# Fourteen table loads on three semaphores, reordered by first use

**Profile.** One profiled execution on the slowest core, in us unless ns is written; L12 is line 12 of the kernel. 1 busy time (PEld: TensorE's weight loads), 2 busy tenths in 40 slices (PEclk: granted clock), 3 DMA queues, 4 the chain that ended last, 5 costly groups with the idle time before them and its releaser, 6 DMA issues. The chain is left out here.

```text
span 3624.1 us, 81697 instructions
## 1 busy us (share of the span) xinstructions
PE 3101.4 (86%) x21332; PEld 2233.6 (62%) x21333; DVE 2056.1 (57%) x6931; ACT 1819.0 (50%) x5051; POOL 1241.0 (34%) x1756
## 2 busy tenths in 40 slices
PE   5997698989899899889888989888894149999998
PEld 5886355656565555556555555555552138888887
DVE  4774466665666666556665566656662654444443
ACT  1110466666666666666666666666662013333332
POOL 6850343433343334334343333334331102222222
PEclk9999799998998999989998899989995569999999
DMA  9981323232223223222322223222222204434342
GB/s 214 255 204 44 70 68 72 70 74 64 69 73 73 66 64 78 67 69 66 74 67 72 61 66 75 73 69 66 74 56 76 73 25 113 118 110 117 111 115 68
DMA packets 264749, 311.70 MB, mean 86 GB/s; under 512 B 27506, under 2 KB 221198, under 8 KB 263398
## 3 DMA queue, kind: packets, MB, share of 16 engines
q1 hardware_dynamic: 239430, 265.73, 29.7%
q0 software_dynamic: 22720, 41.32, 4.2%
q10 hardware_dynamic: 2256, 1.64, 0.2%
HBM read 225.83 MB, written 84.26 MB: 86 GB/s over the span
## 5 line engine op out<-in xcount | busy, mean ns | idle before, releaser
L872 DVE TENSOR_REDUCE neg_max<-psS 91x1 f32<-91x273 f32 x2304 | 876.6, 431 | 469.2 <-PE psS L577 330.2
L745 ACT ACTIVATE Pr<-psE 91x273 f32<-91x273 f32 x2304 | 793.7, 398 | 418.6 <-PE psE L587 358.1
L577 PE MATMUL psS<-Ks,Qs 96*91 96x273 bf16 x2304 | 572.0, 312 | 172.8 <-DVE neg_max L872 157.1
L587 PE MATMUL psE<-Qs,Ks 104*91 104x273 bf16 x2304 | 536.1, 306 | 7.6 <-ACT Pr L745 4.3
L577 PEld LDWEIGHTS psS<-Ks,Qs 96*91 96x91 bf16 x2304 | 278.2, 130 | 339.5 <-DVE neg_max L872 247.1
L597 PE MATMUL psAttn<-Pr,V 128*32 128x273 f32 x4608 | 415.1, 434 | 0.0
L1105 POOL DMA_INDIRECT routed_rows<-row,slot x192 | 187.9, 979 | 615.9 <-DVEq L979 518.0
L1342 ACT ACTIVATE hidT<-psH,b_sb 128x256 f32<-128x256 f32 x456 | 174.4, 481 | 434.9 <-PE psH L1291 434.8
L1084 POOL TENSOR_TENSOR qk_r<-qk_f,parts 96x273 f32<-96x273 f32 x256 | 175.1, 684 | 579.0 <-ACT qk_f L780 578.9
L1578 POOL DMA_INDIRECT out_rows<-res,dest x152 | 151.0, 993 | 642.9 <-DVE res L1538 611.1
L587 PEld LDWEIGHTS psE<-Qs,Ks 104*91 104x91 bf16 x2304 | 298.2, 131 | 76.5 <-ACT Pr L745 58.1
(11 more groups left out here) (214 smaller groups left out, 4815.0 us busy)
## 6 DMA issues: line engine op xcount, KB each, us to landing
qk_parts<-parts SPq DMA_DIRECT2D x256, 153.6 KB, 3.1
img<-in_x SPq DMA_DIRECT2D x28, 1344.0 KB, 23.1
w_now<-in_L_ffn_w SPq DMA_DIRECT2D x76, 384.0 KB, 3.5
Qs<-qk_parts SPq DMA_DIRECT2D x128, 153.6 KB
Qs<-qk_parts SPq DMA_DIRECT2D x192, 102.4 KB
Ks<-qk_parts SPq DMA_DIRECT2D x64, 307.1 KB
rowC<-routed_rows SPq DMA_DIRECT2D x76, 196.0 KB, 2.4
w_rest<-in_L_ffn_w SPq DMA_DIRECT2D x152, 96.0 KB, 3.4
```

Of the source, the lines that this page charges most:

```text
L577: nc.tensor.matmul(psS[u % 3][0:P, 0:NTOK], Qs[par][0:KH, hd, P * qt:P * qt + P], Ks[par][0:KH, hd, :], start=True, stop=True).then_inc(sc ...
L587: nc.tensor.matmul(psE[u % 2][0:P, 0:NTOK], Ks[par][0:SHIFTED, 4 * g + j, P * kt:P * kt + P], Qs[par][0:SHIFTED, 4 * g + j, :], start=True ...
L745: nc.scalar.activation(Pr[u % 12][0:P, :], psE[u % 2][0:P, 0:NTOK], ACT.Exp).then_inc(exped, 1)
L872: nc.vector.reduce_max(neg_max[par][:, qt, 4 * g + j:4 * g + j + 1], psS[u % 3][0:P, 0:NTOK], AX.X, negate=True).then_inc(maxed, 1)
```

**Starting point.**

| what | value |
|---|---|
| time, median of 3 runs | 3623.53 us (3618.57 to 3627.18) |
| the profiled execution's own time | 3625.89 us |
| its span | 3624.1 us |
| mean granted TensorE clock over the span | 0.909 |
| start of `experts` to the first VectorE operation that reads a load (2780.0 to 2801.6 us) | DMA engines busy 0.72, 164 GB/s |
| tables, before the search (2801.6 to 2820.2 us) | VectorE busy 16.47 of 18.60 us |
| search and its last tables (2820.2 to 2951.0 us) | VectorE busy 85.90, TensorE 25.81 of 130.80 us |
| expert tiles, first part (2951.0 to 3250.0 us) | TensorE busy 292.42 of 299.00 us, clock 0.98 |
| expert tiles, second part (3250.0 to 3624.0 us) | TensorE busy 363.83 of 374.00 us, clock 0.99 |

**Computes.**

```python
N = xf.shape[0]
capacity = int(CAPACITY_FACTOR * N / E)
probs = softmax(xf @ switch_w + switch_b)
prob_max, routes = max(probs), argmax(probs)
sort_idx = lexsort((-prob_max, routes))          # by expert, then by probability
...                                              # rank within the expert
keep = rank < capacity
h = gelu(einsum('ecd,edf->ecf', buf[:E], w1) + b1[:, None, :], approximate=False)
o = einsum('ecf,efd->ecd', h, w2) + b2[:, None, :]
y = where(keep[:, None], o[routes, dest_c], xf)
out = y * prob_max[:, None]
```

**Modification.** The fourteen loads are reordered and divided. Five that the tables read go first, on `counts_loaded`; six that the search reads follow, on `search_loaded`; `ident`, `first_of` and `b2_all` go after `w2` and `b1`, on `weights_loaded`, whose count goes from 9 to 12. VectorE waits for the first five ahead of the tables, for the six ahead of the search, and for the weights ahead of `found`. TensorE waits for the six ahead of the search.

```diff
-            for dst, src in ((p_all[:, :], shares(p_d)), (r_all[:, :], shares(r_d)), (tok[:, :], shares(tok_in)),
-                             (start[:, :], start_in), (cnt[:, :], cnt_d[0:1, :].broadcast_to([128, E])),
-                             (tile_no[:, :], tile_in), (lane[:, :], lane_in), (eno[:, :], eno_in),
-                             (label[:, :], label_in), (same_expert[:, :], block_in), (first_of[:, :], first_in),
-                             (steps[:, :], steps_in), (ident[:, :], ident_in),
-                             (b2_all[:, :], b2.rearrange("(o e) d -> o (e d)", o=1).broadcast_to([128, E * D]))):
-                sp.dma_start(dst, src).then_inc(small_loaded, 16)
+            for dst, src in ((cnt[:, :], cnt_d[0:1, :].broadcast_to([128, E])), (start[:, :], start_in), (lane[:, :], lane_in),
+                             (tile_no[:, :], tile_in), (eno[:, :], eno_in)):
+                sp.dma_start(dst, src).then_inc(counts_loaded, 16)
+            for dst, src in ((p_all[:, :], shares(p_d)), (r_all[:, :], shares(r_d)), (label[:, :], label_in),
+                             (steps[:, :], steps_in), (same_expert[:, :], block_in), (tok[:, :], shares(tok_in))):
+                sp.dma_start(dst, src).then_inc(search_loaded, 16)
             for e in range(E):
                 sp.dma_start(w2_sb[:, :, D * e:D * e + D], w2[e].rearrange("(c p) n -> p c n", p=128))\
                   .then_inc(weights_loaded, 16)
-            sp.dma_start(b1_sb[:, :], b1).then_inc(weights_loaded, 16)
+            for dst, src in ((b1_sb[:, :], b1), (ident[:, :], ident_in), (first_of[:, :], first_in),
+                             (b2_all[:, :], b2.rearrange("(o e) d -> o (e d)", o=1).broadcast_to([128, E * D]))):
+                sp.dma_start(dst, src).then_inc(weights_loaded, 16)
...
         def _(pe):
             pe.wait_ge(cleared, 1)
-            pe.wait_ge(small_loaded, 16 * NSMALL)
+            pe.wait_ge(search_loaded, 16 * NSEARCH)
...
-            pe.wait_ge(weights_loaded, 16 * 9)
+            pe.wait_ge(weights_loaded, 16 * NWEIGHTS)
...
             dve.drain().then_inc(cleared, 1)
-            dve.wait_ge(small_loaded, 16 * NSMALL)
+            dve.wait_ge(counts_loaded, 16 * NCOUNTS)
...
             table(t_valid, off[:, :, :])
 
+            dve.wait_ge(search_loaded, 16 * NSEARCH)
             nc.vector.scalar_tensor_tensor(out=mine[:, :], in0=r_all[:, :], scalar=label[:, 0:1], in1=p_all[:, :],
                                            op0=ALU.is_equal, op1=ALU.mult)
...
             dve.drain()
+            dve.wait_ge(weights_loaded, 16 * NWEIGHTS)
             for i, value in enumerate((thr, last_tok)):
                 ts(found[:, i, :], first_of[:, :], value[:, 0:1], None, ALU.mult)
```

More of the change, by code:

```diff
@@ L1193, in hidden @@
             return psH[:, f, 0:TILE]
-        small_loaded, weights_loaded, cleared = sem("small_loaded"), sem("weights_loaded"), sem("cleared")
+        counts_loaded, search_loaded, weights_loaded, cleared = (sem("counts_loaded"), sem("search_loaded"),
+                                                                  sem("weights_loaded"), sem("cleared"))
         counted, totalled, tails_ready, tails_done, tables = (sem("counted"), sem("totalled"), sem("tails_ready"),
@@ L1205, in experts @@
         block = ctx.enter_context(nc.Block())
-        NSMALL = 14
+        NCOUNTS, NSEARCH, NWEIGHTS = 5, 6, E + 4
         @block.sync
@@ L1329, in _ @@
             act.wait_ge(tables, 1)
-            act.wait_ge(weights_loaded, 16 * 9)
+            act.wait_ge(weights_loaded, 16 * NWEIGHTS)
             def x_copy(t, r):
```

**Effect.** The edit saved 0.65% of the run time.

| kernel | time, median (lowest to highest) |
|---|---|
| before, 20 runs | 3626.59 us (3607.93 to 3646.28) |
| changed, 20 runs | 3603.73 us (3586.48 to 3618.76) |

The ratio is 0.9935, with a 95% interval of 0.9917 to 0.9952: faster by 17 to 30 us. The profiled execution of the changed kernel took 3595.58 us, with a span of 3593.7 us.

A forecast was written before the change was run, and what follows sets the result against it. The prediction took the chain of waits from SyncE's first issue to the last small load's landing, then the serial tables, search and expert tiles, as the bound: 3623.5 - 15.5 = 3608 us, range 3602 to 3615.

The forecast's parts named there:

- the last of the fourteen loads bounded the stage before: Before the tables on VectorE: nothing computes until the last small load, `b_all`, lands at 2801.56 us; tables then take 18.6 us.
- what is saved there reaches the end: After the tables: the serial search and expert tiles follow without slack, so the whole saving should reach the end.
- The tables' start: VectorE's tables, waiting for five small loads only, were to start at 2786 us, with the issues out at about 2782.5.
- the 2.7 us of a 196 KB load: Landing time after issue of a 196 KB load, used to estimate when the five small loads land.
- an allowance for five loads of small pieces at once: Extra time, not sized separately, added to the small loads' landing to put the tables' start at 2786 us.
- the forecast gain of 15.5 us: End of the tables: forecast at 2804.6 us against 2820.15 before, a gain of 15.5 us.
- the six search loads land in time: Before the search: the six were to land by the tables' end, 2804.6 us, so no second wait was expected.
- the path to no gain: Search loads share engines with `w2`; search starts near 2818.4, time about 3622 us; chance of within 0.2% was 0.08.
- The tail stores: In the no-gain case, earlier tail stores might also crowd the search loads, taking the time above about 3622 us.
- the three loads moved behind `w2`: Loads moved behind `w2` are read only after the search, over 100 us later.
- The time: Whole kernel: 3608 us forecast, 3602 to 3615; chance of faster by over 0.2% was 0.89, slower by over 0.2% 0.03.

**Why the prediction was right, and where a step of it failed.**

The change put the five loads that the tables of tiles read first in the queue and on a semaphore of their own. The main cause of the gain: the tables, 18.55 us of serial work on VectorE, used to start only when the last of fourteen loads had landed, 21.4 us after the first issue; now they start at 3.9 us and run while the large loads are in flight. The search starts 22.5 us after the first issue instead of 40.0: 17.55 us less, in both traces of the changed kernel. Over twenty runs each, the time went from 3626.59 to 3603.73 us. It takes the order and the semaphores together. With the order put back and the semaphores kept, 1.6 us were left of it; with the new order but one semaphore for all fourteen, the stage was 3.8 us longer than before; with the changed kernel's tables made to wait for the six search loads too, it was 1.2 us longer than before, and the time 3621.24 us, 0.9986 of before (0.9953 to 1.0019).

- That the last of the fourteen loads bounded the stage before, and that what is saved there reaches the end: right. From the search's start to the end it is 803.95 us before and 804.4 after.
- The tables' start, forecast about 5.9 us after the first issue: mis-sized. It was 3.9: 1.8 us until the fifth issue starts, and 2.06 us from there to its landing. The prediction put the 2.7 us of a 196 KB load behind the end of the fifth issue, and about 0.8 us on top as an allowance for five loads of small pieces at once, which was not needed. This accounts for the 2 us between the forecast gain of 15.5 us and the 17.55 measured in the stage.
- The prediction said that the six search loads land in time because all fourteen had landed by 21.4 us and `w2` comes behind them in the queue. The outcome held, by luck, and the reason failed. In the two traces of the changed kernel the last of the six landed 22.27 and 22.18 us after the first issue, and the tables ended at 22.37 and 22.36: 0.1 to 0.2 us were to spare. So the six land later than all fourteen did. In the old order `w2` started 12.5 us after the first issue, behind long issues such as `same_expert` (2.55 us) and `first_of` (2.29 us); in the new order these take 0.43 us each, `first_of` is behind `w2`, and `w2` starts at 6.0 us. With the tables waiting for all eleven loads these landed at 22.15 us, and with `w2` held back until then as well at 18.34. So the path to no gain that the prediction named, `w2` delaying the search loads, was real in kind: it took 3.8 us, which just fits into the time that the tables hide. Its size was too large: it had the search start at 38.3 us, behind the landing of the last `w2` load, and it starts at 22.5. The tail stores that it also feared (GpSimd's stores of zeros behind each expert's rows) cost nothing that shows: the loads land at 22.15 us ahead of them and at 22.18 and 22.27 beside them.
- That the three loads moved behind `w2` (`ident`, `first_of` and `b2_all`, which the trace calls `b_all`) are in time: right. `b_all` was issued at 2801.1 us and landed 6.4 us later; `first_of`, issued just ahead of it, is first read at 2915.2 us. `found`, which reads it, starts 125.9 us after the search's first operation, as before.
- The time, forecast 3608 us, was 3603.73. The forecast took 15.5 us from 3623.5 us, the median of three runs; twenty runs of the same kernel give 3626.59, from which 15.5 us would leave 3611. The low start offset part of a gain that was put too small, and that is luck. The medians are 22.9 us apart, 5.3 more than the stage. No trace shows a place for these. The start of the experts, after code that the change does not touch, lay between 2749.84 and 2799.87 us in the seven traces. The interval of the ratio, 0.9917 to 0.9952, stands for 17.4 to 30.1 us, so 17.55 us lies inside it, at its edge. Whether the 5.3 us are more than this spread stays open.

The Trainium skill, in DMA: Bandwidth & Descriptors, section Queues, rings and completion order, says that each DMA engine consumes its descriptors in ring order, while a later write may still finish before an earlier one. By that rule a small load waits for the large ones issued ahead of it on the same engines, and the traces agree: the same 4 KB load took 15.8 us to landing behind 1.6 MB, and 2.1 us with only small loads ahead of it.

**What to carry to other kernels.**

When one wait covers a group of loads, ask what each reader behind it really reads: here the separate semaphore brought the gain only with its loads issued ahead of the large ones, and the order only with the separate semaphore. After such a change find out when the next group lands, by making the first reader wait for it or from the trace's record of semaphore increments: here it lands 0.1 to 0.2 us ahead of the end of the tables, so shorter tables would be expected to gain no more than that until the search loads are faster or `w2` is issued later. No run here tried it. Where stages that were not touched move by more than the gain, compare the stage, from its first issue to the reader, and not the spans of single executions.

**What the runs showed of the hardware.**

Three loads of 546 KB repeat one source for eight groups of partitions. With `w2` held back, a stretch of 13 us that holds mostly these moved 131 GB/s with the DMA engines busy 0.55; the stretch of `w2` and the first tail stores right after it moved 327 GB/s with the engines busy 1.02 (such shares can read a little over 1).
